# Setup and input blocks of a graph kernel put into one stage: x loaded once into eight slots, the skip added in place, ReLU on GpSimd

## The chip, the core and the metric

The kernel runs on one core of a Trainium2 chip. A core has five engines with queues of their own: TensorE (PE; its weight loads are PEld), VectorE (DVE), ScalarE (ACT), GpSimd (POOL) and SyncE (SP), which here only issues transfers; 16 DMA engines carry these. The metric is the time of one execution on the device in microseconds (us), median of several.

## The reference

Two graph layers over 6250 nodes and 106250 edges (sorted by destination), each behind a layer norm and a ReLU, each with a residual; the second consists of two attention layers. What the change touches is the front of the first one, which needs no edges:

```python
h = jnp.maximum(_layernorm(x, axis=-1), 0.0)
x = x + _L0_gnn_ref(h, node_vec1, src, dst, ...)
...
    s0 = x0 @ W_sc0 * z * inv_m
    s1 = jnp.einsum('nuc,uv->nvc', x1, W_sc1) * z[:, :, None] * inv_m
    h0 = x0 @ W_lin1_0 * z * inv_m
    h1 = jnp.einsum('nuc,uv->nvc', x1, W_lin1_1) * z[:, :, None] * inv_m
```

For every node (256 features, 64 scalar ones and 64 vectors of three) it makes normalized and rectified features, from them the rows h0, h1 that the edges gather later, and x plus a constant times s0, s1, the skip, to which the edges' sums are added later. z is one factor per node.

## The kernel before

Four stages follow each other, with a barrier of all engines between two: setup_stage, input_stage, conv_stage (the edges of the first layer) and gat_stage twice (the attention layers).

setup_stage loads weights, indices and edge data, builds constants on GpSimd, and computes on VectorE a table of steps for the later stages: counts per group of edges (L351 to L373), three passes over parts of the table (L395 to L408), flags of edges (L412 to L422). The table goes to DRAM and comes back in another layout (L266 to L278), the flags go out to DRAM, and a last piece of the table is worked out from what came back (L445 to L455).

input_stage works on 26 blocks (NPB) of 256 nodes; a block is a tile of 128 partitions by two rows of 256 features, 256 KB. Per block: SyncE loads x into one of four slots (L590) and x once more into a second set of slots (L595); VectorE takes mean and variance (statistics, L542 and L546); ScalarE the root (L553); VectorE the reciprocal and the shift (L559, L562); ScalarE normalizes and rectifies in four operations (hidden, L655 and L657); TensorE transposes the result in four parts (transposes, L686); ScalarE copies it out of PSUM (L665); TensorE multiplies by the weights in eight matmuls (products, L698); VectorE adds the half of the result that belongs to the skip, times z, to the second copy of x (skip, four operations, L634 and L636); ScalarE writes the other half, times z, to a tile of rows (L673); SyncE stores both (L600, L602). GpSimd only zeroes the array of node sums, once (L615).

Each engine has the same parts in an order that in_order writes out: pass t does each part for the block t minus its lag. The lags set how far the blocks' chains overlap:

```python
in_order(sp, (-3, load), (0, load_skip), (2, store))
in_order(dve, (0, scales), (-1, statistics), (2, skip))
in_order(act, (0, hidden), (-1, sd), (1, copy_hT), (2, rows))
in_order(pe, (0, transposes), (1, products))
```

Of the kernel before, what the change touches and what calls it, by code (L numbers as in the profile page):

```python
# [18 lines left out]
F32 = mybir.dt.float32  # L19
# [5 lines left out]
P = 128  # L25
N = 6250
E = 106250
D = 256
# [131 lines left out]
def setup_stage(nc, m):  # L160
    io = m.io
    with ExitStack() as ctx:
        def sb(name, shape, dt=F32):
            return ctx.enter_context(nc.sbuf_tensor(name, shape, dt))

        def sem(name):
            return m.sems.enter_context(nc.semaphore(name))

        free = [0]

        def part(parts, width, dt=F32):
            a = m.scratch[0:parts, free[0]:free[0] + width]
            free[0] += width
            assert free[0] <= SCRATCH
            return a if dt == F32 else a.bitcast(dt)

        ends = part(1, 2 * NG, I32)
# [4 lines left out]
        widest = part(1, NG)  # L182
        wide = part(1, NG)
        span = part(1, NG, I32)
        span7 = part(1, NG, I32)
        span5 = part(1, NG, I32)
        wins = part(1, NG)
        ones_row = part(1, NG)
        incl = part(1, NG)
# [5 lines left out]
        hit = part(VP, QV * NG)  # L195
        step = part(VP, QV * 7)
        step_i = part(VP, QV * 3, I32)
# [11 lines left out]
        att = part(P, 4 * D)  # L209
        att_w = part(P, 2 * D)  # L210
        ps_rows = ctx.enter_context(nc.psum_tensor("ps_rows", [P, 512], F32))
        ps_first = ctx.enter_context(nc.psum_tensor("ps_first", [P, 512], F32))

        s_ends = sem("su_ends")
        s_edges = sem("su_edges")
        s_dstrows = sem("su_dstrows")
        s_w = sem("su_weights")
        s_zero = sem("su_zeroed")
        s_pool = sem("su_pool")
        s_dve = sem("su_dve")  # L220
        s_first = sem("su_first_broadcast")
        s_bc = sem("su_rows_broadcast")
        s_tab = sem("su_table_stored")
        s_tabback = sem("su_table_loaded")
        s_flags = sem("su_flags_stored")

        loads = [0]
        block = ctx.enter_context(nc.Block())

        @block.sync  # L230
        def _(sp):
            sp.dma_start(ends, io["dst_ends"]).then_inc(s_ends, 16)
            sp.dma_start(first_i, io["dst_t"][0:1, :]).then_inc(s_ends, 16)
# [23 lines left out]
            for l in range(2):  # L257
# [3 lines left out]
                todo.append((att[:, (2 * l + 1) * D:(2 * l + 2) * D], io[f"ar{l}"].partition_broadcast(P)))  # L261
            for dst, src in todo:
                sp.dma_start(dst, src).then_inc(s_w, 16)
            loads[0] = len(todo)

            sp.wait_ge(s_dve, TABLE_DONE)  # L266
            for q in range(QV):
# [1651 lines left out]
```

## Time and profile before

| | |
|---|---|
| median of three runs | 3570.8 us (3570.21 to 3576.61) |
| the profiled execution: its time, its span | 3563.53 us, 3561.6 us |
| busy share of the span | PE 82%, POOL 71%, DVE 67%, ACT 37% |
| setup stage, to its barrier | 0 to 44.26 us |
| input stage, with its barriers | 44.26 to 145.85 us |
| granted TensorE clock, mean | 0.653 |

The span is the profiled stretch inside the execution; the time includes some 2 us around it. Clock 1.00 is 2.4 GHz and 0.50 is 1.2 GHz. The row of shares is an average over stages with different limits.

### The profile page before, as it was taken

Reading aid. Unit: us, or ns where it says so; the run is one execution under the profiler, and the core shown is the slowest. Engines: PE = TensorE matmul, PEld = TensorE weight load, DVE = VectorE, ACT = ScalarE, POOL = GpSimd, SP = SyncE. Lnnn points to the kernel's source line nnn. Section 1 sums busy time; section 2 is a strip of 40 time slices with the busy share of each in tenths; the row PEclk is TensorE's granted clock in tenths of the full one; section 3 lists DMA queues with packets and bytes.
Section 4 is the critical chain, followed back from the end, with each engine's and each line's share of the span. In section 5 each row is a group of like instructions: output and inputs, shape, how many; then the busy total and the mean of one; then the engine's idle time right before and its main releaser. Section 6 shows DMA issues by size and latency. Waiting matters only on the chain. (4 is left out here: it accounts for less than half of the span.)

```text
span 3561.6 us, 105041 instructions
## 1 busy us (share of the span) xinstructions
PE 2924.3 (82%) x33900; PEld 2181.8 (61%) x33901; DVE 2374.0 (67%) x7260; ACT 1316.7 (37%) x4738; POOL 2538.0 (71%) x2519
## 2 busy tenths in 40 slices
PE   3788888888888758989898989875888888888886
PEld 2455555555555546767677777754666666666665
DVE  6587778787777736666666666654666666666665
ACT  3633333333333224444444444432333333333332
POOL 3277777777777647777777777746777777777773
PEclk9898899999898855555555555555555555555555
DMA  6644444444444334444444444433444444444442
GB/s 198 220 131 131 127 128 134 127 131 127 130 129 128 117 91 124 126 128 124 124 124 125 124 126 127 124 87 110 123 121 122 121 121 123 125 127 122 122 122 84
DMA packets 259185, 450.20 MB, mean 126 GB/s; under 512 B 83953, under 2 KB 162357, under 8 KB 259007
## 3 DMA queue, kind: packets, MB, share of 16 engines
q0 software_dynamic: 119808, 334.13, 33.4%
q1 hardware_dynamic: 139327, 115.47, 10.6%
q8 instruction: 23, 0.38, 0.0%
q14 instruction: 27, 0.22, 0.0%
HBM read 389.29 MB, written 60.10 MB: 126 GB/s over the span
## 5 line engine op out<-in xcount | busy, mean ns | idle before, releaser
L1465 POOL DMA_INDIRECT nodes<-z_rows,scratch x1664 | 1675.5, 1007 | 610.3 <-issue 481.9
L961 POOL DMA_INDIRECT scratch<-h_rows,scratch x832 | 830.8, 999 | 328.7 <-issue 308.6
L1542 PE MATMUL ge_part<-nodes,scratch 128*32 128x64 f32 x13312 | 444.1, 311 | 30.6 <-DVE scratch L1725 27.5
L1437 ACT COPY scratch<-ge_part 128x260 f32<-128x260 f32 x208 | 78.1, 375 | 960.8 <-PE ge_part L1547 960.8
L1542 PEld LDWEIGHTS ge_part<-nodes,scratch 128*32 128x32 f32 x13312 | 345.8, 166 | 68.3 <-DVE scratch L1725 41.6
L1099 DVE TENSOR_TENSOR nodes<-ce_w,scratch 128x768 f32<-128x768 f32 x416 | 377.0, 948 | 0.0
L1005 PE MATMUL ce_part<-nodes,scratch 128*32 128x128 f32 (+1 forms) x6656 | 314.2, 337 | 76.0 <-DVE nodes L1099 76.0
L1432 ACT ACTIVATE scratch<-scratch 128x32 f32<-128x32 f32 x1664 | 375.3, 309 | 0.1
L985 PE MATMUL ce_w<-fc_sb,scratch 64*128 64x256 f32 x1664 | 268.1, 446 | 97.5 <-ACT scratch L892 97.5
L1725 DVE TENSOR_TENSOR scratch<-scratch 128x256 f32<-128x256 f32 x624 | 242.0, 415 | 143.1 <-ACT ge_fac L1423 99.9
L1005 PEld LDWEIGHTS ce_part<-nodes,scratch 128*32 128x32 f32 x6656 | 201.6, 122 | 184.4 <-DVE nodes L1099 94.6
L985 PEld LDWEIGHTS ce_w<-fc_sb,scratch 64*128 64x128 f32 x1664 | 164.2, 211 | 224.8 <-issue 195.0
L1556 PE MATMUL ge_sum<-scratch 128*128 128x128 f32 x832 | 248.1, 452 | 0.0
L1678 DVE TENSOR_TENSOR scratch<-nodes,ge_er 128x32 f32<-128x32 f32 x208 | 38.7, 186 | 307.2 <-DMA nodes<-z_rows,scratch 307.1
L1487 PE MATMUL ge_hotT<-scratch 128*128 128x4 f32 x416 | 119.6, 358 | 145.5 <-DVE scratch L744 145.5
L1527 PEld LDWEIGHTS ge_sum<-ge_fac,lane_sel 36*128 36x128 f32 x832 | 187.2, 311 | 63.8 <-issue 55.8
L924 ACT COPY nodes<-ce_part 128x512 f32<-128x512 f32 x104 | 60.9, 585 | 436.0 <-PE ce_part L1005 427.6
L1097 DVE TENSOR_TENSOR nodes<-ce_w,scratch 128x512 f32<-128x512 f32 x208 | 143.3, 689 | 106.8 <-DMA scratch<-h_rows,scratch 92.7
L1494 PE MATMUL ge_er<-scratch 128*128 128x16 f32 x832 | 212.4, 376 | 1.1 <-ACT scratch L1396 1.1
L1487 PEld LDWEIGHTS ge_hotT<-scratch 128*128 128x128 f32 x416 | 106.2, 315 | 161.3 <-issue 111.4
L1527 PE MATMUL ge_sum<-ge_fac,lane_sel 36*128 36x1 f32 x832 | 204.8, 347 | 0.0
L1688 DVE TENSOR_TENSOR_SCAN scratch<-scratch,ge_eT 36x128 f32<-36x128 f32 x208 | 98.1, 472 | 148.9 <-PE ge_eT L1500 148.9
(217 smaller groups left out, 5502.1 us busy)
## 6 DMA issues: line engine op xcount, KB each, us to landing
nodes<-z_rows,scratch POOLq DMA_INDIRECT x1664
nodes<-hT SPq DMA_DIRECT2D x56, 256.0 KB
scratch<-x SPq DMA_DIRECT2D x52, 256.0 KB, 3.2
scratch<-h_rows,scratch POOLq DMA_INDIRECT x832
z_rows<-scratch SPq DMA_DIRECT2D x28, 264.0 KB
z_rows<-nodes SPq DMA_DIRECT2D x28, 264.0 KB
nodes<-x_skip SPq DMA_DIRECT2D x28, 256.0 KB, 3.0
x_rows<-nodes SPq DMA_DIRECT2D x28, 256.0 KB
```

Source lines behind the costliest of these rows:

```text
L961: nc.gpsimd.indirect_dma_start(xg[u][:, i * D:(i + 1) * D], None, m.h_rows, bass.IndirectOffsetOnAxis(ap=idx[r][:, k:k + 1], axis=0)).then ...
L985: ins = nc.tensor.matmul(ps_w[q][:, 2 * half + a, :, :].rearrange("p k f -> p (k f)"), hidT[u][rows, col:col + P], m.fc1[rows, :], start=T ...
L1005: ins = nc.tensor.matmul(here, hots[u][:, at:at + TW], these, start=(q == 0 and c == 0), stop=(q == 1), skip_group_check=True)
L1099: ins = V.tensor_tensor(out[:, :, 1 + 3 * k:4 + 3 * k, :], w[:, :, 2 + k:3 + k, :].broadcast_to([P, UNIT, 3, MUL]), x[:, :, 1:4, :], ALU.mult)
L1432: ins = nc.scalar.activation(weighted(k, h), one_hot(r, k), ACT.Copy, scale=ex[u][:, h * (G + 1) + k:h * (G + 1) + k + 1])
L1465: nc.gpsimd.indirect_dma_start(zg[r][:, k * ZW:(k + 1) * ZW], None, m.z_rows[layer], bass.IndirectOffsetOnAxis(ap=idx[r][:, k:k + 1], axis ...
L1487: nc.tensor.matmul(ps_er4, selT, erw[r], start=True, stop=True).then_inc(er4_ps, 1)
L1494: ins = nc.tensor.matmul(ps_er[:, q * W:(q + 1) * W], hotT[:, q * P:(q + 1) * P], er4, start=(q == 0), stop=True, skip_group_check=True)
L1527: nc.tensor.matmul(ps_sum[u][:, FAC + c:FAC + c + 1], m.lane_sel[:, c * P:(c + 1) * P], fac[u][:, :], start=(c == 0), stop=True, skip_grou ...
L1542: ins = nc.tensor.matmul(ps_part[j * TW:(j + 1) * TW, h * HF:(h + 1) * HF], weighted(k, h), zg[r][:, k * ZW + h * HF:k * ZW + (h + 1) * HF ...
L1556: nc.tensor.matmul(ps_sum[u][:, c * NW:(c + 1) * NW], sums[:, c * P:(c + 1) * P], pick[u], start=False, stop=True, skip_group_check=True)
L1725: return V.tensor_tensor(out, one.broadcast_to([P, NB // 2, HEADS, TW]), by.broadcast_to([P, NB // 2, HEADS, TW]), ALU.mult)
```

## The change

setup_stage, input_stage and their barrier become one front_stage with the same 26 blocks. x is loaded once per block into one of eight slots, with two neighbouring rows on a partition (pairs_of); the skip is added into that slot and stored from it. ReLU moves to GpSimd: with the mean subtracted alone, since the positive factor 1/deviation can be multiplied in later; scales now makes the products of z and that factor (b.rz), which skip and rows use. skip and rows count their two halves t separately. GpSimd zeroes the node sums in 26 pieces, one behind each block's ReLU. Setup's operations stand between the blocks: on VectorE step_counts ahead of block 1's statistics, node_places, table, edge_flags and others in rounds 2, 3, 4, 8 and 16; on SyncE the weights and tables ahead of a block's store. table does the three passes at once, on operands three times as wide. The sums of weights for the attention move from VectorE to TensorE (rounds 13 to 16). The order of each engine is now the loop over n that is written out in it, without in_order's lags. conv_stage and gat_stage are unchanged.

```diff
+PAIRS = 2 * D
+X_SLOTS = 8
+ROW_SLOTS = 3
...
+def pairs_of(t, n):
+    return t[n * PB:(n + 1) * PB, :].rearrange("(p t) d -> p (t d)", t=2)
...
+def front_stage(nc, m):
...
+        b.x = [part(P, PAIRS) for _ in range(X_SLOTS)]
+        b.h = [part(P, PAIRS) for _ in range(2)]
+        b.hT = [part(P, 2 * PB) for _ in range(2)]
+        b.rows = [part(P, PAIRS) for _ in range(ROW_SLOTS)]
...
+            def load(n):
+                r = n % X_SLOTS
+                if n >= X_SLOTS:
+                    sp.wait_ge(st_skip[r], 16 * (n // X_SLOTS))
+                sp.dma_start(b.x[r], pairs_of(io["x"], n)).then_inc(x_in[r], 16)
...
+            def between(n):
+                lo, hi = slice(0, MUL), slice(MUL, 2 * MUL)
+                if n == 0:
+                    line_rows()
...
+                elif n == 7:
+                    table_out()
...
+                elif n == 11:
+                    table_in()
...
+                elif n in range(14, 14 + HEADS):
+                    flags_out(n - 14)
...
+            def store(n):
+                sp.wait_ge(s_rows, 2 * n + 2)
+                r = n % ROW_SLOTS
+                sp.dma_start(pairs_of(m.h_rows, n), b.rows[r]).then_inc(st_rows[r], 16)
+                sp.wait_ge(s_skip, 2 * n + 2)
+                r = n % X_SLOTS
+                sp.dma_start(pairs_of(m.x_skip, n), b.x[r]).then_inc(st_skip[r], 16)
+            load(0)
+            load(1)
+            sp.dma_start(m.nvec[:, 0:NT], io["nvec_t"]).then_inc(s_nvec, 16)
             sp.dma_start(ends, io["dst_ends"]).then_inc(s_ends, 16)
             sp.dma_start(first_i, io["dst_t"][0:1, :]).then_inc(s_ends, 16)
...
+            load(2)
+            first_layer()
+            for n in range(3, X_SLOTS):
+                load(n)
+            for n in range(NPB):
+                between(n)
+                store(n)
+                if X_SLOTS <= n + 6 < NPB:
+                    load(n + 6)
...
+            def zero(n):
+                nc.gpsimd.memset(m.nodes[:, n * 4 * PB:(n + 1) * 4 * PB], 0.0)
+            def hidden(n):
+                u = n % 2
+                x, h = tile(b.x[n % X_SLOTS]), tile(b.h[u])
+                pool.wait_ge(s_mv, n + 1)
+                if n >= 2:
+                    pool.wait_ge(s_pT, n - 1)
+                for t in range(2):
+                    mean = b.mv[u][:, 2 * t:2 * t + 1]
+                    nc.gpsimd.tensor_scalar(h[:, t, 0:MUL], x[:, t, 0:MUL], mean, 0.0, ALU.subtract, ALU.max)
+                    ins = nc.gpsimd.tensor_scalar(h[:, t, MUL:D].rearrange("p (c v) -> p c v", c=3),
+                                                  x[:, t, MUL:D].rearrange("p (v c) -> p c v", c=3), mean, 0.0, ALU.subtract, ALU.max)
+                ins.then_inc(s_h, 1)
...
+            counters()
+            for n in range(NPB + 0):
+                if n < NPB:
+                    hidden(n)
+                if n == 1:
+                    lanes()
+                elif n == 2:
+                    heads()
+                elif n == 12:
+                    attention()
+                if n < NPB:
+                    zero(n)
...
-            in_order(sp, (-3, load), (0, load_skip), (2, store))
...
-            in_order(dve, (0, scales), (-1, statistics), (2, skip))
...
-            in_order(act, (0, hidden), (-1, sd), (1, copy_hT), (2, rows))
...
+            def transposes(n):
+                h = tile(b.h[n % 2])
...
+            def products(n):
+                u = n % 2
...
                 pe.wait_ge(s_hT, n + 1)
...
                 for t in range(2):
+                    if n >= 2:
+                        pe.wait_ge(s_rows, 2 * (n - 2) + t + 1)
...
-            in_order(pe, (0, transposes), (1, products))
+                    ins.then_inc(s_pO, 1)
+            pair_scales()
+            for n in range(NPB + 1):
+                if n < NPB:
+                    transposes(n)
+                if n >= 1:
+                    products(n - 1)
...
+            def statistics(n):
+                u = n % 2
+                dve.wait_ge(x_in[n % X_SLOTS], 16 * (n // X_SLOTS + 1))
+                x = tile(b.x[n % X_SLOTS])
+                for t in range(2):
+                    ins = V.bn_stats(b.stat[u][:, 6 * t:6 * t + 6], x[:, t, :])
+                ins.then_inc(s_bn, 1)
+                dve.wait_ge(s_bn, n + 1)
+                for t in range(2):
+                    ins = V.bn_aggr(b.mv[u][:, 2 * t:2 * t + 2], b.stat[u][:, 6 * t:6 * t + 6])
+                ins.then_inc(s_mv, 1)
+            def scales(n):
+                u = n % 2
+                dve.wait_ge(s_sd, n + 1)
+                V.reciprocal(b.rs[u], b.sd[u]).then_inc(s_rs, 1)
+                dve.wait_ge(s_rs, n + 1)
+                z = m.nvec[:, NT + 4 * n:NT + 4 * n + 4].rearrange("p (k t) -> p k t", k=2)
+                V.tensor_tensor(b.rz[n % 4].rearrange("p (k t) -> p k t", k=2), z,
+                                b.rs[u].rearrange("p (o t) -> p o t", o=1).broadcast_to([P, 2, 2]), ALU.mult).then_inc(s_rz, 1)
...
+            def skip(n, t):
+                dve.wait_ge(s_pO, 2 * n + t + 1)
+                dve.wait_ge(s_rz, n + 1)
+                sk = tile(b.x[n % X_SLOTS])
+                zc = b.rz[n % 4][:, 2 + t:3 + t]
+                V.scalar_tensor_tensor(sk[:, t, 0:MUL], pO[n % 2][t][:, D:D + MUL], zc, sk[:, t, 0:MUL], ALU.mult, ALU.add)
+                V.scalar_tensor_tensor(
+                    sk[:, t, MUL:D].rearrange("p (v c) -> p v c", c=3),
+                    pO[n % 2][t][:, D + MUL:2 * D].rearrange("p (c v) -> p v c", c=3), zc,
+                    sk[:, t, MUL:D].rearrange("p (v c) -> p v c", c=3), ALU.mult, ALU.add).then_inc(s_skip, 1)
...
+            for n in range(NPB + 2):
+                if n == 1:
+                    pair_scales()
+                    step_counts()
+                if n >= 2:
+                    skip(n - 2, 0)
+                    skip(n - 2, 1)
+                if n < NPB:
+                    statistics(n)
+                if 1 <= n <= NPB:
+                    scales(n - 1)
+                if n == 2:
+                    node_places()
+                elif n == 3:
+                    table()
+                elif n == 4:
+                    edge_flags()
+                elif n == 8:
+                    lane_places()
+                    second_weights()
+                elif n == 16:
+                    block_places()
...
+            for n in range(NPB + 2):
+                if n < NPB:
+                    deviation(n)
+                    copy_hT(n)
+                if 1 <= n <= NPB:
+                    rows(n - 1, 0)
+                    rows(n - 1, 1)
```

The first place is one pass of VectorE in the steady part. Before (in_pO is the result of the products, in_x_in and in_skip_in the loads, in_sd the root):

```order
L559 RECIPROCAL scratch<-scratch 128x2 [waits in_sd]
L562 SCALAR_TENSOR_TENSOR scratch<-scratch 128x2 [waits in_rs]
L542 BN_STATS scratch<-scratch 128x6 [waits in_x_in0]
L542 BN_STATS scratch<-scratch 128x6
L546 BN_AGGR scratch<-scratch 128x2 [waits in_bn]
L546 BN_AGGR scratch<-scratch 128x2
L634 SCALAR_TENSOR_TENSOR scratch<-in_pO,nvec,scratch 128x64 [waits in_skip_in1,in_pO]
L636 SCALAR_TENSOR_TENSOR scratch<-in_pO,nvec,scratch 128x192
L634 SCALAR_TENSOR_TENSOR scratch<-in_pO,nvec,scratch 128x64
L636 SCALAR_TENSOR_TENSOR scratch<-in_pO,nvec,scratch 128x192
```

In the change (fr_pO, fr_x_in and fr_sd are the same things, fr_rz the factors):

```order
L584 SCALAR_TENSOR_TENSOR nodes<-fr_pO,scratch,nodes 128x64 [waits fr_rz,fr_pO]
L585 SCALAR_TENSOR_TENSOR nodes<-fr_pO,scratch,nodes 128x192
L584 SCALAR_TENSOR_TENSOR nodes<-fr_pO,scratch,nodes 128x64 [waits fr_rz,fr_pO]
L585 SCALAR_TENSOR_TENSOR nodes<-fr_pO,scratch,nodes 128x192
L562 BN_STATS scratch<-nodes 128x6 [waits fr_x_in7]
L562 BN_STATS scratch<-nodes 128x6
L566 BN_AGGR scratch<-scratch 128x2 [waits fr_bn]
L566 BN_AGGR scratch<-scratch 128x2
L572 RECIPROCAL scratch<-scratch 128x2 [waits fr_sd]
L575 TENSOR_TENSOR scratch<-nvec,scratch 128x4 [waits fr_rs]
```

Before, a pass does scales, then the statistics of the next block, then the four operations of skip for the block three behind that; now the four operations of skip come first, each half behind its own products, then the statistics of the block two ahead of theirs, then scales.

The second place is the ReLU of one block and what stands behind it on its engine. Before, on ScalarE (in_nm is the shift of scales, in_strows the store of an earlier block's rows):

```order
L655 ACTIVATE scratch<-scratch 128x64 [waits in_nm]
L657 ACTIVATE scratch<-scratch 128x64x3
L655 ACTIVATE scratch<-scratch 128x64
L657 ACTIVATE scratch<-scratch 128x64x3
L553 ACTIVATE scratch<-scratch,eps 128x2 [waits in_mv]
L665 COPY scratch<-in_pT 128x512 [waits in_pT]
L673 ACTIVATE scratch<-in_pO,nvec 128x256 [waits in_strows0,in_skip]
```

In the change, on GpSimd (fr_mv is the end of the statistics, fr_pT the transposes of the block two before):

```order
L441 TENSOR_SCALAR nodes<-nodes,scratch 128x64 [waits fr_pT,fr_mv]
L442 TENSOR_SCALAR nodes<-nodes,scratch 128x192
L441 TENSOR_SCALAR nodes<-nodes,scratch 128x64
L442 TENSOR_SCALAR nodes<-nodes,scratch 128x192
L430 MEMSET nodes 128x1024
```

The four operations moved to GpSimd, wait for the statistics in place of the shift, and have the zeroing of one piece behind them. TensorE's order within a round is the same in both: the transposes of a block, then the products of the block before it.

## Rows read from the trace of the kernel before

**Rows 1.** Stages: stretch, length, busy of PE, PEld, DVE, ACT, POOL, clock, DMA, GB/s

```profile
0.00:44.26 44.26, 3.15 (x4) 1.01 (x5) 28.38 (x111) 0.02 (x1) 3.83 (x22) 1.00 0.51 148
44.26:145.85 101.59, 68.16 (x312) 50.46 (x312) 60.17 (x261) 81.48 (x209) 27.84 (x1) 0.99 0.84 269
145.85:1250.00 1104.15, 922.22 (x10104) 602.85 (x10104) 864.51 (x1466) 352.36 (x938) 830.80 (x832) 0.89 0.43 127
```

**Rows 2.** TensorE by stretch: length, busy (instructions), granted clock, DMA share, GB/s

```profile
80.00:130.00 50.00, 37.97 (x181) 1.00 0.97 308
139.32:143.80 4.48, 0.00 (x0) 0.98 0.69 233
1130.00:1133.50 3.50, 1.92 (x10) 1.00 0.42 104
1133.50:1136.90 3.40, 3.39 (x38) 0.50 0.56 176
```

**Rows 3.** Timeline of one block of the input stage: start, length, engine, line, operation

```profile
125.44 0.66 PE L686 MATMUL in_pT<-ident,scratch 128*128 128x128 f32 x4 [0.49 <-ACT scratch L657]
...
125.71 0.41 DVE L636 SCALAR_TENSOR_TENSOR scratch<-in_pO,nvec,scratch 128x192 f32<-128x192 f32 x1
...
125.97 1.99 PE L698 MATMUL in_pO<-lin_sb,scratch 128*128 128x256 f32 x8
...
126.03 0.16 DVE L559 RECIPROCAL scratch<-scratch 128x2 f32<-128x2 f32 x1
...
126.30 0.74 DVE L542 BATCH_NORM_STATS2 scratch<-scratch 128x6 f32<-128x256 f32 x2
...
127.20 0.25 DVE L546 BATCH_NORM_AGGREGATE scratch<-scratch 128x2 f32<-128x6 f32 x2 [0.15 <-DVE scratch L542]
...
128.00 0.28 DVE L634 SCALAR_TENSOR_TENSOR scratch<-in_pO,nvec,scratch 128x64 f32<-128x64 f32 x1 [0.56 <-PE in_pO L698]
...
128.20 0.41 DVE L636 SCALAR_TENSOR_TENSOR scratch<-in_pO,nvec,scratch 128x192 f32<-128x192 f32 x1
```

**Rows 4.** Timeline of TensorE at the beginning of the input stage

```profile
53.58 1.12 PE L686 MATMUL in_pT<-ident,scratch 128*128 128x128 f32 x4 [1.23 <-ACT scratch L657]
...
54.48 3.62 PE L698 MATMUL in_pO<-lin_sb,scratch 128*128 128x256 f32 x8
...
58.54 1.89 PE L698 MATMUL in_pO<-lin_sb,scratch 128*128 128x256 f32 x8
```

**Rows 5.** Timeline of GpSimd in setup, and its one operation in the input stage

```profile
1.77 0.28 POOL L296 TENSOR_SCALAR_AFFINE_SELECT ident<-ident 128x128 f32<-128x128 f32 x1 [0.25 <-POOL headsel L294]
...
3.06 0.41 POOL L309 TENSOR_SCALAR_AFFINE_SELECT lane_sel<-lane_sel 36x256 f32<-36x256 f32 x1
...
44.26 27.84 POOL L615 MEMSET nodes<- 128x33280 f32 x1 [39.66 <-POOLq L162]
```

**Rows 6.** Timeline of setup's issues and VectorE's chain, and the input stage's first load

```profile
0.74 0.35 SPq L232 DMA_DIRECT2D scratch<-dst_ends  x1
...
3.14 0.66 DVE L351 CAST scratch<-scratch 1x416 f32<-1x416 int32 x1
...
8.82 0.16 DVE L373 TENSOR_SCALAR nsteps<-scratch 1x2 int32<-1x2 int32 x1
...
12.18 0.33 DVE L395 TENSOR_SCALAR scratch<-ps_rows,scratch 108x104 f32<-108x104 f32 x1
...
21.08 1.23 DVE L412 TENSOR_TENSOR scratch<-scratch 104x1024 f32<-104x1024 int32 x1
...
44.64 1.94 SPq L590 DMA_DIRECT2D scratch<-x  x4
...
47.40 0.75 DVE L542 BATCH_NORM_STATS2 scratch<-scratch 128x6 f32<-128x256 f32 x2 [7.69 <-DMA scratch<-x]
```

**Rows 7.** Timeline of the last block's addition and the convolution's first instruction

```profile
139.32 0.28 DVE L634 SCALAR_TENSOR_TENSOR scratch<-in_pO,nvec,scratch 128x64 f32<-128x64 f32 x1 [0.60 <-PE in_pO L698]
...
145.85 0.06 DVE L1190 MEMSET scratch<- 128x1 f32 x1 [5.40 <-PEq L568]
```

More of the change, by code:

```diff
@@ L181, in setup_stage @@
         spans = part(1, NB * NG)
[L182 to L189, printed above, removed]
+        widest, wide, wins, ones_row, incl = [part(1, NG) for _ in range(5)]
+        span, span7, span5 = [part(1, NG, I32) for _ in range(3)]
         rows3 = part(1, 3 * NG)
@@ L282, in _ @@
-            for h in range(HEADS):
-                sp.dma_start(by_head[h], flags).then_inc(s_flags, 16)
-            sp.dma_start(m.run_flags, runs).then_inc(s_flags, 16)
+            load(2)
[7 more added lines that the diff above has]
+                    load(n + 6)
             sp.wait_ge(s_tabback, 64)
@@ new lines, in heads, with attention @@
+            def heads():
+                nc.gpsimd.memset(head_of, 0.0).then_inc(s_heads, 1)
+                pool.wait_ge(s_heads, 1)
+                for half in range(2):
+                    for c in range(2):
+                        at = c * HEADS + 2 * c + half
+                        ins = nc.gpsimd.memset(head_of[half * MUL:half * MUL + MUL, at:at + 1], 1.0)
+                    ins.then_inc(s_heads, 1)
+                    pool.wait_ge(s_heads, half + 2)
+            def attention():
+                pool.wait_ge(s_w, 16 * WEIGHTS)
+                nc.gpsimd.tensor_tensor(
+                    att_sel.rearrange("p (a c h) -> p a c h", a=4, c=2),
+                    att_col.rearrange("p (a c o) -> p a c o", a=4, o=1).broadcast_to([P, 4, 2, HEADS]),
+                    head_of.rearrange("p (o c h) -> p o c h", o=1, c=2).broadcast_to([P, 4, 2, HEADS]),
+                    ALU.mult).then_inc(s_sel, 1)
@@ new lines, in att_terms @@
+            def att_terms(l):
+                pe.wait_ge(s_att_wT, l + 1)
+                pe.wait_ge(s_sel, 1)
+                terms = att_sel.rearrange("p (l k c h) -> p l k c h", l=2, k=2, c=2)
+                for o in range(2):
+                    for c in range(2):
+                        at = (2 * l + o) * 2 * HEADS
+                        out = ps_rows[:, at:at + 2 * HEADS].rearrange("p (k h) -> p k h", k=2)
+                        ins = nc.tensor.matmul(out, wT[:, c * D + o * P:c * D + (o + 1) * P], terms[:, l, :, c, :],
+                                               start=(c == 0), stop=(c == 1), skip_group_check=True)
+                ins.then_inc(s_att, 1)
@@ L343, in _ @@
+            V.memset(m.lin1[:], 0.0)
+            V.memset(m.fc0[:], 0.0).then_inc(s_zero, 1)
             V.memset(m.eps[:], EPS)
-            V.memset(runs, LOW)
-            V.memset(flags, 0.0)
             V.memset(m.tab[:, VT:VT + 1], SPARE)
@@ L443, in _ @@
-            dve.wait_ge(s_tabback, 64)
-            block, first, lead = [m.tab[:, 3 * VT + 1 + k * QT:3 * VT + 1 + (k + 1) * QT] for k in range(3)]
-            done(V.tensor_scalar(final_i, m.tab[:, VT + 1:2 * VT + 1:4], PB.bit_length() - 1, None, ALU.arith_shift_right))
-            done(V.tensor_scalar(final, final_i, float(REAL - 1), None, ALU.min))
-            V.memset(done_by[:, 0:1], 0.0)
-            V.memset(quad_ones, 1.0)
-            done(V.memset(final[:, 0:1], 0.0))
-            done(V.tensor_tensor_scan(done_by[:, 1:QT + 1], quad_ones, final, 0.0, ALU.add, ALU.min))
@@ L1866, in build @@
         m = allocate(nc, ctx, io)
[L1867 to L1868 removed]
+        front_stage(nc, m)
         with nc.cleanup_on_exit():
```

701 lines of the change are left out of this document (331 added, 370 removed).

## The prediction

> **What bounds the kernel now.** I read the stages first, as busy time of each engine in a stretch [rows 1]. The program is four stages in a row with a barrier between them: setup (to 44.26 us), input (to 145.85), convolution (to about 1250) and two attention layers. The change touches the first two. The convolution issues 832 gathers from GpSimd in 1104 us, one every 1.33 us, and neither it nor the attention layers change by an instruction; so the question is only when the convolution's first instruction starts, 145.85 us before. Every microsecond there moves the end by one.
>
> Next I read the input stage itself. Between 80 and 130 us its DMA engines are busy 0.97 of the time at 308 GB/s while TensorE is busy 38 of 50 us [rows 2]. Four transfers of 256 KB per block (x twice, two stores) are 1.05 MB, or 3.4 us at that rate; 26 blocks between the first statistics at 47.40 [rows 6] and the last block's addition at 139.32 [rows 7] took 3.5 us each. So the input stage runs at the pace of its transfers, and setup in front of it is VectorE's chain of small dependent operations and then a table that goes out to DRAM and back.
>
> **What the change takes away.** The second load of x goes: three transfers per block, 0.79 MB, 2.6 us at the same rate. The barrier and the 44 us in front of it go from the path, because setup's operations now stand between blocks. ScalarE, busy 81 of the stage's 102 us [rows 1], loses four ReLU operations per block to GpSimd; I count that at nothing, since it was not what set the pace. The zeroing of the node array is cut into 26 pieces of 1024 columns, about 0.86 us each by the 27.84 us for 33280 [rows 5]; each follows its block's ReLU on GpSimd while TensorE and VectorE work, so it costs nothing unless ReLU plus zeroing come to more than a block's period. SyncE has fewer transfers of x and only waits for landings of blocks long stored; loads run six blocks ahead. If that cover failed, a load's 2.8 us [rows 6] would come onto the path.
>
> **What the change adds: a chain through four engines in every block.** In the kernel before, a pass of VectorE takes the statistics of block t+1 ahead of the addition of block t-2, and ReLU waits only for these statistics, so the blocks' chains overlap three deep. In the new order VectorE does, in round n, the two additions of block n-2, then the statistics of block n, and waits in its queue order. The additions wait for the products of n-2; TensorE issues those products behind the transposes of n-1; these wait for GpSimd's ReLU of n-1; and that waits for the statistics of n-1, one round earlier on VectorE. One round is therefore the whole chain, with nothing overlapped: addition, statistics, ReLU, transposes, products, addition.
>
> Its length, from rows of one block [rows 3]. Products end to the first instruction of the addition 0.04 (127.96 to 128.00); to its second 0.20; from there to the next VectorE instruction 0.32 (125.71 to 126.03); statistics to their end 1.15 (126.30 to 127.45): 1.71 together. GpSimd's start after another engine: 0.25, its idle time behind a semaphore [rows 5]. ReLU itself: H. TensorE's start 0.05. Transposes to the first product 0.53, eight products 1.99. That is 4.53 + H at the full clock. With the additions split in two halves the first half hides beside the second four products, and I have counted only the second.
>
> H is four GpSimd tensor_scalar operations, two of 64 and two of 192 columns, which the trace of before does not show. The nearest rows are one-pass operations of GpSimd: 0.28 us for 128 columns and 0.41 for 256 [rows 5], 0.13 per 128 columns on a base of 0.15; that gives 0.215 and 0.345, so H = 1.12. Below, at the memset's 0.84 ns per column and no base, 512 columns make 0.43; above, with the rows' rate doubled for the 192-column reads that step over three elements, 1.8. I take 1.12, the value of the rows that are nearest in kind and size. The Trainium skill, GPSIMD Engine Reference, section Performance pitfalls for Q7 kernels, speaks against this edit: it gives about 2.9 cycles per element instead of 1.9 for reads whose step is over 8 bytes, and these step 12 bytes. An estimate by its 1.2 GHz is 1.13 us of element time alone, against the 0.43 of the memset's row, and it would lengthen the sum by some 12 us; no run here shows it yet.
>
> **TensorE's clock.** The products took 3.62 us at the start of the stage and 1.89 a block later [rows 4], the same instructions at 1.2 and at 2.4 GHz; at the low level the transposes reach the first product after 0.90 (53.58 to 54.48). In rows 80 to 130 TensorE is busy 0.76 of the time and keeps 1.00 [rows 2]. In the convolution a stretch with 1.92 of 3.5 us busy (0.55) ends in a fall to 0.50, which lasted through the next 3.39 busy microseconds of 3.40 [rows 2]; after the last product of the input stage it fell as well, 4.5 us idle. In the new round at the full clock TensorE works 2.5 us of 5.65 in one piece and stands still for 3.1: more like the convolution's stretch that ended in a fall than like the input stage. At the low level a round is 4.53 + 0.37 + 1.63 + 1.12 = 7.65 us with 4.5 us of work in one piece, behind which the clock may come back for a round, as it did behind that stretch. I choose four rounds in five at the low level: 0.8 x 7.65 + 0.2 x 5.65 = 7.25 us.
>
> **The sum.** Start: first issue 0.74, load of x 2.76, statistics 1.15 [rows 6, 3], some 1.4 for the node factors (an estimate: their load is third in the queue), then the step counts, 5.84 us from 3.14 to 8.98 [rows 6], which stand ahead of block 1's statistics: these end at 13.0. Then 24 rounds, 174.0. The table of steps, three passes in 8.9 us before (12.18 to 21.08) [rows 6], stands once between two blocks with wider operations, beside some 3 us in which VectorE waits anyway; the flags and the node places fit there too: 2 us for what sticks out, with 0 and 5 as bounds. Tail behind block 25's statistics: 0.25 + 1.12 + 0.05 + 0.90 + twice 3.62, then 6.53 from the last products to the convolution as before (139.32 to 145.85) [rows 7]: 16.1 at the low level, 12.5 at the high one, 15.4 in the mixture. Together 13.0 + 174.0 + 2 + 15.4 = 204.4 against 145.85: 58.5 us later. The profiled execution took 3563.53, the median of the three shown 3570.8; 7 us apart, which is about what a measurement of this kernel can tell from no change (0.2%, 7.1 us). On its own time the sum is 3622, on the median 3629.
>
> **Rivals.** The full clock holds (0.25). Then a round is 5.65 and the front end 13.0 + 135.6 + 2 + 12.5 = 163.1, 17 us later: 3588. For it: the input stage before kept 1.00 throughout, and an idle stretch of 4.5 us was needed after its last product. Against it: the convolution's row above. The Trainium skill, TensorE: Matmul & The Clock Gate, section "HAM oscillation — how this bites in real kernels", tells of a loop whose bursts are parted by waits and where every burst starts slow. By that every round would be a low one: 13.0 + 183.6 + 2 + 16.1 = 214.7, 69 us later, 3640.
>
> Not slower (0.07): GpSimd works at the memset's rate, H = 0.43, its start costs nothing, and the clock holds. A round is then 1.71 + 0.43 + 0.05 + 0.53 + 1.99 = 4.71, and the front end 13.0 + 113.0 + 11.5 = 137.5, 8 us earlier: 3562. The point where it turns is a round of about 4.9 us at the full clock. The transfers alone would allow 2.6 us per round and put the convolution at about 90 us; the order of the queues leaves no way to that pace. For this rival: the memset's row. Against it: every other GpSimd row has a base of over 0.1 us.
>
> GpSimd far slower than any row here (0.04): H = 3, a round of 9.1, 45 us more than forecast, 3674.
>
> **How the numbers follow.** Forecast, the serial round mostly at 1.2 GHz: 0.64, 3629; its own bounds are H from 0.8 to 1.8. The range runs from the rival with the full clock at its middle, 3588, to the low clock in every round with H = 1.8: a round of 8.33, front end 13.0 + 199.9 + 3 + 16.8 = 232.7, 87 us later, 3658. That leaves out the not-slower case, half of the full-clock case at most and the slow GpSimd, under 0.2 together. Faster by over 0.2%: 0.04, from the rival with the cheap ReLU. Within 0.2%: 0.06, the rest of it and the short end of the full-clock case. Slower: 0.90.
>
> **What would show it.** In the changed profile, the first convolution instruction near 204 us; 24 equal rounds of about 7 us; the longest wait of VectorE in front of the addition, released by the products; TensorE idle in front of the transposes, released by GpSimd's ReLU of 1.1 us; a DMA share well under 0.97, near 0.4; the products of eight at 3.6 us more often than at 2.0, with a clock near 0.6. ScalarE and GpSimd are idle more than half of the stage. Later stages keep their lengths. I am wrong if rounds come at under 5 us, if VectorE's wait sits elsewhere (loads of x, the table), or if the convolution's length moves with its start.

## The result and the profile after

The changed kernel takes 3672.1 us (median of 8, 3667.7 to 3676.6) beside 3570.5 us of the kernel before (8 runs of the same chip): a ratio of 1.028, interval 1.0272 to 1.0294. That is 102 us slower where 58.5 were forecast, and above the range (3588 to 3658). The profiled execution took 3671.58, its span is 3669.7.

I read the stretches first, with the columns of [rows 1]. The first is the whole front end up to the convolution's first instruction, then two pieces of its steady part.

```profile
0.00:248.40 248.40, 118.96 (x348) 89.39 (x349) 79.28 (x336) 49.89 (x110) 107.85 (x160) 0.67 0.32 107
60.00:120.00 60.00, 28.70 (x81) 21.53 (x82) 14.64 (x65) 11.73 (x26) 27.27 (x36) 0.62 0.35 114
120.00:180.00 60.00, 31.87 (x101) 25.00 (x99) 18.27 (x81) 13.29 (x31) 25.21 (x33) 0.67 0.43 149
```

No engine is busy much over half of the time, the DMA engines 0.35 to 0.43 (0.97 before, [rows 2]), and the granted clock is 0.62 to 0.67. Nothing is at its limit, so a chain must set the pace. The timeline of one round shows it (start, length, engine, line, as in [rows 3, 4]; in square brackets the engine's idle time ahead of the instruction and who ended it):

```profile
100.27 3.62 PE L528 MATMUL fr_pO<-lin_sb,nodes 128*128 128x256 f32 x8
...
103.93 0.28 DVE L584 SCALAR_TENSOR_TENSOR nodes<-fr_pO,scratch,nodes 128x64 f32<-128x64 f32 x1 [1.10 <-PE fr_pO L528]
104.13 0.41 DVE L585 SCALAR_TENSOR_TENSOR nodes<-fr_pO,scratch,nodes 128x192 f32<-128x192 f32 x1
104.46 0.74 DVE L562 BATCH_NORM_STATS2 scratch<-nodes 128x6 f32<-128x256 f32 x2
...
105.24 0.25 DVE L566 BATCH_NORM_AGGREGATE scratch<-scratch 128x2 f32<-128x6 f32 x2
...
105.58 0.53 POOL L441 TENSOR_SCALAR nodes<-nodes,scratch 128x64 f32<-128x64 f32 x1 [5.38 <-DVE scratch L566]
...
106.08 1.01 POOL L442 TENSOR_SCALAR nodes<-nodes,scratch 128x192 f32<-128x192 f32 x1
107.07 0.49 POOL L441 TENSOR_SCALAR nodes<-nodes,scratch 128x64 f32<-128x64 f32 x1
107.54 1.01 POOL L442 TENSOR_SCALAR nodes<-nodes,scratch 128x192 f32<-128x192 f32 x1
108.50 0.95 POOL L430 MEMSET nodes<- 128x1024 f32 x1
...
108.61 1.11 PE L513 MATMUL fr_pT<-ident,nodes 128*128 128x128 f32 x4 [4.72 <-POOL nodes L442]
...
111.47 0.28 DVE L584 SCALAR_TENSOR_TENSOR nodes<-fr_pO,scratch,nodes 128x64 f32<-128x64 f32 x1 [5.74 <-PE fr_pO L528]
```

Each piece begins where the one before ends: products, addition, statistics, ReLU (105.58 to 108.55), transposes, and again VectorE waiting 5.74 us for the products. The grouped rows of the front end from block 1's statistics on give the same for all these blocks (count, busy us, mean ns of one, then the idle time ahead and who ended it):

```profile
L442 POOL TENSOR_SCALAR nodes<-nodes,scratch 128x192 f32<-128x192 f32 x50 | 51.3, 1025 | 0.0
L441 POOL TENSOR_SCALAR nodes<-nodes,scratch 128x64 f32<-128x64 f32 x50 | 26.9, 537 | 126.0 <-DVE scratch L566 126.0
...
L513 PE MATMUL fr_pT<-ident,nodes 128*128 128x128 f32 x100 | 27.9, 434 | 116.6 <-POOL nodes L442 116.6
...
L584 DVE SCALAR_TENSOR_TENSOR nodes<-fr_pO,scratch,nodes 128x64 f32<-128x64 f32 x52 | 14.7, 284 | 156.9 <-PE fr_pO L528 150.4 <-issue 6.5
```

From VectorE's timeline come the first and last round and the convolution's start (as in [rows 6, 7]):

```profile
11.96 0.73 DVE L562 BATCH_NORM_STATS2 scratch<-nodes 128x6 f32<-128x256 f32 x2
...
231.54 0.74 DVE L562 BATCH_NORM_STATS2 scratch<-nodes 128x6 f32<-128x256 f32 x2
...
248.40 0.06 DVE L1281 MEMSET scratch<- 128x1 f32 x1 [5.04 <-PEq L185]
```

Twenty-four rounds between 11.96 and 231.54 are 9.15 us each, and the convolution starts 102.55 us later than before (145.85, [rows 7]), which is about the whole loss.

### The profile page after: what moved, and what is told of

Read it like the earlier page. It is cut to its first block and busy times, and to the rows that moved or that the text cites. A ratio compares the mean times of both kernels' runs of the same rounds, so it can differ in the third digit from the quotient of the medians.

```text
span 3669.7 us, 104786 instructions
## 1 busy us (share of the span) xinstructions
PE 2977.4 (81%) x33932; PEld 2224.4 (61%) x33933; DVE 2361.9 (64%) x7224; ACT 1284.7 (35%) x4638; POOL 2617.8 (71%) x2656
```

## The experiments

Theory A of the expectations is that the serial chain through the engines sets the pace; its rivals put the loss elsewhere (loads, clock). Beyond that stands the question what made its rounds 9.15 us instead of 7.25: the price of GpSimd's columns (E, F) or TensorE's clock (C, D). "First gather" below is GpSimd's first gather of the convolution in the profiled execution: 147.64 us before, 250.17 changed. The kernel before, run again beside each experiment, stood at 3570.6 to 3572.6 us.

**The order alone.** The statistics of block n now stand ahead of the addition of n-3 in VectorE's loop; ScalarE's loop follows, the small tiles get four to six slots, and two of setup's pieces (lane_places and second_weights) go from round 8 to 12. ReLU stays on GpSimd.

```diff
-            for n in range(NPB + 2):
+            for n in range(NPB + 3):
...
-                if n >= 2:
-                    skip(n - 2, 0)
-                    skip(n - 2, 1)
                 if n < NPB:
                     statistics(n)
                 if 1 <= n <= NPB:
                     scales(n - 1)
+                if n >= 3:
+                    skip(n - 3, 0)
+                    skip(n - 3, 1)
```

> ReLU stays on GpSimd; on VectorE the statistics of block n and the factors of n-1 come ahead of the additions, which are those of block n-3, and ScalarE's copies and rows lag in step (small buffers get four to six slots). Theory A (nothing overlaps in the new order): the rounds overlap and run at GpSimd's own pace, ReLU 2.97 plus zeroing 0.95 plus a start, 4.0 us; the convolution starts near 126, median near 3550. Rival B (TensorE's low clock sets the pace): a round costs transposes and products at the low level, 4.6 us, start near 140 and the clock at 0.50 to 0.65. Rival C (GpSimd's work is the bound in any order): rounds stay at 9.

Measured: 3555.1 us, ratio to the kernel before 0.9965 (0.9951 to 0.9978), first gather 131.33. A stretch (columns as above):

```profile
60.00:90.00 30.00, 20.98 (x112) 16.92 (x111) 21.86 (x88) 12.87 (x35) 28.28 (x38) 0.98 0.84 284
```

The timeline of GpSimd, from one block's first ReLU operation to the next block's:

```profile
92.39 0.49 POOL L441 TENSOR_SCALAR nodes<-nodes,scratch 128x64 f32<-128x64 f32 x1
...
95.30 0.95 POOL L430 MEMSET nodes<- 128x1024 f32 x1
...
96.22 0.50 POOL L441 TENSOR_SCALAR nodes<-nodes,scratch 128x64 f32<-128x64 f32 x1
```

The round falls from 9.15 to 3.83 us with the same operations, and GpSimd, busy 28.3 of 30 us, becomes the bound. VectorE now waits for the next x in some rounds (1.60 us at 97.49), but GpSimd's ReLU stands idle for only 1.9 us in all between 40 and 110 us. The order is the cause: 117 us of the median hang on it. The clock comes back by itself, to 0.98.

**ReLU on VectorE, order as changed.**

```diff
-                    nc.gpsimd.tensor_scalar(h[:, t, 0:MUL], x[:, t, 0:MUL], mean, 0.0, ALU.subtract, ALU.max)
+                    V.tensor_scalar(h[:, t, 0:MUL], x[:, t, 0:MUL], mean, 0.0, ALU.subtract, ALU.max)
...
                 if n < NPB:
                     statistics(n)
+                    hidden(n)
```

> The four ReLU operations of a block go from GpSimd to VectorE, behind the statistics; order and everything else as in the change. Theory A (the round is one serial chain and GpSimd's 2.97 us of ReLU is a term of it): the term becomes about 1.0 us (four operations between VectorE's 0.16 for 128 packed columns and 0.41 for 192), the round goes from 9.15 to about 7.1 us, the convolution starts near 197 instead of 248.4, median near 3621. Rival B (what counts is TensorE's low clock, not GpSimd): the round falls by more than the term only if the clock holds at 1.00; if the clock stays near 0.65 and ReLU does not count, the time stays near 3672. Rival C (GpSimd is the bound by its own work): with its work gone the rounds go to VectorE's pace, about 3.5 us, convolution start near 110.

Measured: 3635.1 us (1.0187, 1.0172 to 1.0203), first gather 202.19. One ReLU on VectorE and the next engine's start:

```profile
92.30 0.25 DVE L582 TENSOR_SCALAR nodes<-nodes,scratch 128x64 f32<-128x64 f32 x1
92.46 0.46 DVE L583 TENSOR_SCALAR nodes<-nodes,scratch 128x192 f32<-128x192 f32 x1
92.84 0.25 DVE L582 TENSOR_SCALAR nodes<-nodes,scratch 128x64 f32<-128x64 f32 x1
93.00 0.46 DVE L583 TENSOR_SCALAR nodes<-nodes,scratch 128x192 f32<-128x192 f32 x1
...
93.52 1.11 PE L497 MATMUL fr_pT<-ident,nodes 128*128 128x128 f32 x4 [2.85 <-DVE nodes L583]
```

ReLU takes 1.16 us here, about the H that was forecast for GpSimd, and 24 rounds from block 1's statistics (20.89) take 6.91 us each, where the forecast's 7.25 without GpSimd's start of 0.25 is 7.0. So the model of the round held, and GpSimd's price is what it lacked: 37 us by the medians.

That the time is within 6 us of the forecast's 3629, and 14 above the expectation's 3621, is partly chance, for this kernel pays something else as well. GpSimd's zeroing no longer stands behind a ReLU and runs ahead in long stretches, and block 1's statistics end at 21.91 instead of 12.98, behind two small operations that last as long as such a stretch:

```profile
8.94 8.96 POOL L430 MEMSET nodes<- 128x1024 f32 x10
...
9.20 8.76 DVE L603 TENSOR_SCALAR scratch<-scratch 1x104 int32<-1x104 int32 x1
```

In the changed kernel the same operation took 0.20 us. Without these 8.9 us, an estimate from this one trace, the price would be some 46 us instead of 37, and the time 3626.

**What GpSimd charges for.** Three kernels keep the change and alter the four operations: the 192 columns read in sequence instead of every third, so that the features come out in another order; one maximum with a constant, which leaves out the subtraction of the mean; and two operations with constants for one half, one with a pointer (an operand read per partition) for the other, both without that subtraction.

```diff
-                    ins = nc.gpsimd.tensor_scalar(h[:, t, MUL:D].rearrange("p (c v) -> p c v", c=3),
-                                                  x[:, t, MUL:D].rearrange("p (v c) -> p c v", c=3), mean, 0.0, ALU.subtract, ALU.max)
+                    ins = nc.gpsimd.tensor_scalar(h[:, t, MUL:D],
+                                                  x[:, t, MUL:D], mean, 0.0, ALU.subtract, ALU.max)
```

```diff
-                    nc.gpsimd.tensor_scalar(h[:, t, 0:MUL], x[:, t, 0:MUL], mean, 0.0, ALU.subtract, ALU.max)
+                    nc.gpsimd.tensor_scalar(h[:, t, 0:MUL], x[:, t, 0:MUL], 0.0, None, ALU.max)
...
```

```diff
+                nc.gpsimd.tensor_scalar(h[:, 0, 0:MUL], x[:, 0, 0:MUL], 0.0, 0.0, ALU.subtract, ALU.max)
...
+                nc.gpsimd.tensor_scalar(h[:, 1, 0:MUL], x[:, 1, 0:MUL], mean, None, ALU.max)
...
```

> The two 192-column ReLU operations read and write their columns in the order in which they lie, without the step over three elements; the features come out in another order (the computation is changed in that). Theory S (the 12-byte step of the read is what makes ReLU dear): 1.01 us becomes 0.68 or less, ReLU of a block 2.3 or less, rounds 0.6 us or more shorter, some 16 us in all. Theory E (GpSimd pays for every column about 4 ns whatever the step, by the difference of 1.01 and 0.50 for 128 columns): 1.01 stays and so does the time, near 3672.

> The four ReLU operations on GpSimd become one maximum with a constant each; the subtraction of the mean is left out. It asks what makes a column cost 4 ns. Theory E (a column of a GpSimd operation costs what its element costs, whatever is done with it): 64 columns stay at 0.50 us, 192 columns at 1.01 us, and the first gather stays within 3 us of 250 us. Theory F (the second operation, or the operand read from a pointer for each partition, is what is dear, and the cheap rows of the trace before, 0.28 us for 128 columns, are the price of a single operation): 64 columns near 0.25 us and 192 columns near 0.5 us; the ReLU falls from 3.0 to about 1.5 us, the round to about 7.6 us, the first gather to about 213 us and the time to about 3636 us.

> The two halves of a block's ReLU on GpSimd get different forms (the subtraction of the mean is left out in both): the first 128 rows two operations with constants (subtract 0, maximum with 0), the second 128 rows one maximum with an operand read through a pointer for each partition. In the changed kernel, with both, 64 columns took 0.54 us and 192 took 1.02 us; with one operation and a constant (e5_one_op) 0.38 and 0.77 us. Theory F1 (the second operation is what costs the difference): first half 0.54 and 1.02 us, second half 0.38 and 0.77 us. Theory F2 (the pointer is what costs it): first half 0.38 and 0.77 us, second half 0.54 and 1.02 us. In both the ReLU takes 2.7 us and the first gather comes at about 240 us.

GpSimd's groups of the steady part, with the sequential read:

```profile
L442 POOL TENSOR_SCALAR nodes<-nodes,scratch 128x192 f32<-128x192 f32 x40 | 37.0, 924 | 0.0
L441 POOL TENSOR_SCALAR nodes<-nodes,scratch 128x64 f32<-128x64 f32 x40 | 20.7, 517 | 102.8 <-DVE scratch L566 102.8
```

With one operation and a constant:

```profile
L442 POOL TENSOR_SCALAR nodes<-nodes 128x192 f32<-128x192 f32 x40 | 30.8, 770 | 0.0
...
L441 POOL TENSOR_SCALAR nodes<-nodes 128x64 f32<-128x64 f32 x40 | 15.3, 381 | 103.0 <-DVE scratch L566 103.0
```

With the split forms (L440 and L441 two constants, L443 and L444 a pointer):

```profile
L441 POOL TENSOR_SCALAR nodes<-nodes 128x192 f32<-128x192 f32 x20 | 18.7, 937 | 0.0
L444 POOL TENSOR_SCALAR nodes<-nodes,scratch 128x192 f32<-128x192 f32 x20 | 16.9, 843 | 0.0
L443 POOL TENSOR_SCALAR nodes<-nodes,scratch 128x64 f32<-128x64 f32 x20 | 9.0, 450 | 0.0
L440 POOL TENSOR_SCALAR nodes<-nodes 128x64 f32<-128x64 f32 x19 | 8.7, 459 | 95.1 <-DVE scratch L568 95.1
```

The barest operation takes 0.381 us for 64 columns and 0.770 for 192. A second operation adds 0.08 and 0.17, the pointer 0.07 and 0.07, and these parts add up to the change's price (0.53 and 1.01; 0.54 and 1.03 in its rows). Neither of the pure theories F1 and F2 holds: both parts cost something, and neither is the main part. That is the columns: (0.770 - 0.381) / 128 = 3.0 ns each in the barest form, three times the 1.0 ns per column of the rows that the forecast took ((0.41 - 0.28) / 128, [rows 5]). This form still has the step over three elements in its 192 columns. In the full form the step costs 0.10 us of 1.03, and read in sequence the columns are 3.2 ns each ((0.924 - 0.517) / 128); in the barest form no run takes it away. The Trainium skill, GPSIMD Engine Reference, section Performance pitfalls for Q7 kernels, gives half as much again for such a step; here it is a tenth, and the measurement decides. The three were run once each: 3668.5, 3657.3 and 3662.0 us; first gathers 243.81, 229.46 and 236.29. The one-operation kernel saves 2 x 0.16 + 2 x 0.26 = 0.82 us per block (both sizes, two of each), 20 over 24 rounds, and its first gather comes 20.7 earlier.

**TensorE's clock.** Extra products into an unused piece of PSUM behind the products of 17 of the 24 rounds, 16 of them and then 7.

```diff
+            def filler():
+                for k in range(7):
+                    nc.tensor.matmul(ps_first[:, 0:256], m.ident[:, :], m.lin1[:, 0, :], start=True, stop=True,
+                                     skip_group_check=True)
...
+                if 4 <= n <= 11 or 17 <= n < NPB:
+                    filler()
```

> TensorE does sixteen more matmuls of 256 columns behind the products in 17 of the rounds (4 to 11 and 17 to 25), into a PSUM bank that nobody reads then; the waits of all others stay. Theory A with the clock as its second term: these matmuls take 3.5 to 4 us at 2.4 GHz and fit into the 4.8 us in which TensorE waits, the clock holds at 1.00, products take 1.99 and not 3.62, a round is 7.3 instead of 9.15, some 32 us less, median near 3640. If the clock is nothing, or the matmuls stay at the low level, they take 6.9 us, more than the wait, and the time rises by about 17 times 2 us. Rival B (the clock is the whole loss): rounds fall below 5 us.

> The filler of e6_filler cut from 16 to 7 extra products per round (17 of the 24 rounds), so that it ends before the ReLU does. Theory C (the slow TensorE clock is the second term of the loss: products 3.1 to 3.6 us instead of 1.9, transposes 1.1 instead of 0.6): at full clock the 14 extra instructions take 3.1 us of the 4.7 us in which TensorE waits; the granted clock rises to 0.9 or more in those stretches, products fall to 1.9 us, rounds from 9.15 to about 7.3 us, the first gather comes some 25 to 32 us earlier (218 to 225 us) and the median falls to 3640 to 3650. Theory D (what sets the round does not pass through TensorE's clock, or the shorter filler does not lift the clock): 3672 or more, since the filler then takes 6.2 us at the low clock and delays the transposes by about 1.5 us in each of 17 rounds (up to 3697).

Sixteen: 3684.0 us (1.0318, 1.0302 to 1.0333), first gather 257.94, where 3640 was expected. One call is two instructions in the trace, so the sixteen take 7.07 us and not 3.5 to 4:

```profile
95.19 7.07 PE L510 MATMUL fr_first<-lin_sb,ident 128*128 128x256 f32 x32
...
99.01 1.02 POOL L442 TENSOR_SCALAR nodes<-nodes,scratch 128x192 f32<-128x192 f32 x1
...
102.10 0.60 PE L518 MATMUL fr_pT<-ident,nodes 128*128 128x128 f32 x4
```

In the rounds with filler TensorE is busy throughout, at clock 1.00, but the transposes queue behind the filler, 2.1 us past the ReLU's end, and a round takes 9.07 us, no better than before. Of the 7.8 us by which the first gather is late, 6.0 lie behind the last block's statistics, where the last filler stands ahead of that block's products. Seven: 3645.3 us (1.0209, 1.0193 to 1.0225), first gather 219.75. Stretches of the second, with filler, without, with:

```profile
60.00:90.00 30.00, 22.89 (x112) 19.15 (x113) 10.19 (x44) 7.88 (x17) 16.64 (x22) 1.00 0.44 144
120.00:150.00 30.00, 18.70 (x64) 15.73 (x64) 9.41 (x43) 6.67 (x16) 11.88 (x16) 0.61 0.37 129
150.00:180.00 30.00, 23.19 (x112) 19.33 (x112) 10.34 (x45) 8.00 (x18) 15.51 (x20) 1.00 0.37 122
```

And one of its rounds, from transposes to transposes 7.11 us:

```profile
162.49 0.66 PE L518 MATMUL fr_pT<-ident,nodes 128*128 128x128 f32 x4 [1.71 <-POOL nodes L442]
162.99 1.89 PE L533 MATMUL fr_pO<-lin_sb,nodes 128*128 128x256 f32 x8
...
164.72 3.19 PE L510 MATMUL fr_first<-lin_sb,ident 128*128 128x256 f32 x14
...
169.60 0.66 PE L518 MATMUL fr_pT<-ident,nodes 128*128 128x128 f32 x4 [1.70 <-POOL nodes L442]
```

Work that nobody needs makes the kernel 27 us faster, because it brings the clock back: products 1.89 us instead of 3.62.

**Both terms away.** ReLU on VectorE and six extra products in the same 17 rounds.

> The ReLU on VectorE as in e1_relu_vector, and 6 extra products in 17 of the 24 rounds as in e7_filler_short: both terms of the loss are taken away, the order of the chain stays. If the round is the serial chain with these two terms, the two gains add: e1_relu_vector brought the first gather 48 us forward and e7_filler_short 30 us, so 250 - 48 - 30 = 172 us here (give or take 6), rounds with filler near 5.9 us, a median of 3592 to 3612, which is still slower than the kernel before. If the two are the same loss counted twice (the clock low only because of the ReLU's wait, or the reverse), the first gather stays at 195 to 202 us and the time near 3630.

Measured: 3610.8 us (1.0102, 1.0084 to 1.0120), 61 us under the changed kernel where 37 + 27 = 64 would be the sum; the median lies at the top of the range expected. The profiled execution, 3615 us, the slowest of the four, has its first gather at 191.22, 59 us earlier than the changed kernel where 48 + 30 = 78 would be the sum, and 13 behind what was expected at the latest. One round in it takes 18.57 us between rounds of 5.2, and here too VectorE's instructions end with a stretch of GpSimd's zeroing:

```profile
61.35 12.56 POOL L430 MEMSET nodes<- 128x1024 f32 x14
61.48 12.47 DVE L589 TENSOR_SCALAR nodes<-nodes,scratch 128x64 f32<-128x64 f32 x1
...
74.02 1.11 PE L502 MATMUL fr_pT<-ident,nodes 128*128 128x128 f32 x4 [12.13 <-DVE nodes L590]
```

The same instruction takes 0.25 us a round later. So this round has the missing 13 us; the 8.8 us at the start, as with ReLU on VectorE alone, are in the expectation already. That the zeroing holds VectorE is read from ends that agree to about 0.1 us in two kernels; no run spaces the zeroing out again, and beside the second such stretch of the earlier kernel (63.82 to 76.67) VectorE's longest instruction took 1.63 us, so what decides it stays open. At clock 1.00 the other rounds are 5.23 us, as two additions on VectorE show:

```profile
142.01 0.28 DVE L575 SCALAR_TENSOR_TENSOR nodes<-fr_pO,scratch,nodes 128x64 f32<-128x64 f32 x1 [1.39 <-PE fr_pO L517]
...
147.24 0.28 DVE L575 SCALAR_TENSOR_TENSOR nodes<-fr_pO,scratch,nodes 128x64 f32<-128x64 f32 x1 [1.35 <-PE fr_pO L517]
```

The other theory, one loss counted twice, wanted a time near 3630. By the median and by these rounds the two terms add, in the main.

**The loads saved.** x of blocks 8 to 25 once more into a tile that nobody reads.

```diff
+                if n >= X_SLOTS:
...
+                    sp.dma_start(again, pairs_of(io["x"], n)).then_inc(s_again, 16)
```

> x of blocks 8 to 25 is loaded a second time, into a spare slot that nobody reads, which gives the stage back the 18 loads of 256 KB that the change saves over these blocks. Theory A (the stage is bound by its chain of VectorE, GpSimd and TensorE; its DMA engines are busy 0.2 to 0.4 of the time): no change, within 3 us of 3672, first gather at 248 to 253 us. Theory G (the saved loads are a gain that the loss hides): about 0.85 us for each of 18 loads, 15 us slower, 3687.

Measured: 3675.1 us (1.0291, 1.0275 to 1.0307), first gather 248.34: no change. Loading x once, the change's plainest saving, is worth nothing while the chain sets the pace.

**A faster version.** The new order, and the ReLU of t=1 on VectorE.

```diff
-                for t in range(2):
+                for t in range(1):
...
+                V.tensor_scalar(h[:, 1, 0:MUL], x[:, 1, 0:MUL], mean, 0.0, ALU.subtract, ALU.max)
```

> The statistics run ahead of the addition as in e2_ahead, and the ReLU of a block's second 128 rows moves to VectorE, so GpSimd's work per block halves, from four operations (3.0 us) to two (1.5 us) beside a zeroing of 0.95 us that the next block does not wait for. Theory A (in e2_ahead GpSimd bounds the round at 3.9 us, and nothing else is near): the round falls to what VectorE has to do, two additions with their four operations (2.4 us) and statistics (0.5 us) plus 0.7 us of ReLU, some 3.4 us or less; conv's first gather at 113 to 122 us, a median of 3533 to 3545. Theory B (the loads and stores of x bound the round already, as VectorE's waits of 1.6 us for x in e2_ahead could also be read): the round stays at 3.9 us, conv's first gather stays near 131 us and the median near 3555.

Measured: 3551.1 us (0.9941, 0.9928 to 0.9955), first gather 123.06, the fastest here. Its steady stretch:

```profile
60.00:90.00 30.00, 22.05 (x114) 17.77 (x113) 25.23 (x104) 12.72 (x34) 17.71 (x23) 0.96 0.94 320
```

And VectorE's longest wait for x in it, from its timeline:

```profile
85.39 0.75 DVE L564 BATCH_NORM_STATS2 scratch<-nodes 128x6 f32<-128x256 f32 x2 [3.63 <-DMA nodes<-x]
```

Rounds without such a wait are some 3.15 us with VectorE busy nearly throughout, so theory A holds for them; but the DMA engines are now at 0.94 and x is late in some rounds (3.63 us once), so theory B holds for the rest. The first gather misses A's range by 1 us, the median by 6.

## Why the prediction was wrong

- **What bounds the front end, and the order.** Held. One serial chain per round, VectorE's longest wait ahead of the addition and released by the products, TensorE's ahead of the transposes and released by GpSimd; the new order alone removes it.
- **H, the ReLU on GpSimd: the step that failed.** The prediction took "1.12, the value of the rows that are nearest in kind and size", with 1.8 as its upper bound; measured 2.97. (That is from the first start to the last end; the rows' lengths overlap a little and add up to 3.12.) Those rows are another operation on the same engine, and a column costs three times as much in the barest tensor_scalar and nearly four times ((1.025 - 0.537) / 128 = 3.8 ns) in this one. The bound doubled the price of the strided columns alone, while all columns are dear and the step is not; its 1.8 comes out only with their base doubled too, with the rate alone it is 1.5. The estimate that the prediction draws from the Trainium skill, GPSIMD Engine Reference, section Performance pitfalls for Q7 kernels, adds with the rows' base of 0.15 per operation 15 us (25 x 0.61), not 12.
- **GpSimd's start** was 0.25 in the sum; 105.49 to 105.58 is 0.09.
- **The clock.** Forecast: four rounds in five at the low level. Of 24 products of eight alone in their row of the timeline, 16 took 3.62 us and 8 between 2.82 and 3.26, none 1.89, and the transposes ahead of them took 1.11 or 1.12 in every round: each burst began at the low level, and some regained the high one before their end. That is worse than four in five. The Trainium skill, TensorE: Matmul & The Clock Gate, section "HAM oscillation — how this bites in real kernels", describes such bursts that all start slow, and this trace agrees.
- **Start, table and tail.** Held: block 1's statistics end at 12.98 (13.0 forecast), the table's round is 10.9 us instead of 9.15 (2 us allowed), and the tail from block 25's statistics (232.56) to 248.40 is 15.8, where 15.4 and the missing 1.7 of ReLU and start make 17.1.
- **The sum.** With H and the start as measured it is 204.4 + 25 x (1.85 - 0.16) = 246.7, against 248.40. The rival "GpSimd far slower than any row here", given 0.04, said a round of 9.1 and 3674 us: that is what happened. How close it came is luck in part: its start of GpSimd was 0.16 us too long and its clock 0.2 us per round too good (7.25 + 1.69 = 8.94, measured 9.15), and the two nearly cancel.
- **The loads and the zeroing at nothing.** Held: a second load changes nothing, and the zeroing (0.95 us), one piece behind each ReLU, lies under the transposes and products.
- **Later stages.** The attention layers' first gather moves from 1280.71 to 1388.68, 5.4 us more than the convolution's start; these are two single executions, of which the one before lies 7 us under its median. From the first gather of the convolution to that of the attention layers the twelve profiled executions took 1133.1 to 1141.3 us with the same convolution code (1133.1 before, 1138.5 changed, 1135.2 with the second load of x), so 5.4 is within their spread; the three that begin before 150 us are among the shorter ones (1133.1 to 1135.6), and whether a few us follow the start stays open. The medians differ by 101.6, so the front end explains the loss.

## What to carry to other kernels

Before operations move to another engine, price them by rows of the same operation, not only of the same engine; where there are none, the upper bound has to be far, and a serial chain multiplies it by the number of rounds. In a loop written out by hand, look for the instruction that waits for this round's result in front of one that next round's chain begins with: its place alone was worth 117 us here. With the place left as it was, the engine's price was worth 37 us and the clock 27; these lie within the 117. Here the chain that left TensorE idle also lowered its clock (0.62 to 0.67, 0.98 with the new order), so the same wait was paid twice.

## What was not expected of the hardware

- GpSimd's tensor_scalar on 128 partitions: 0.38 us for 64 and 0.77 for 192 columns with one operation and a constant, 0.54 and 1.03 with two operations and a pointer, beside 0.25 and 0.46 of the latter on VectorE. The Trainium skill, GPSIMD Engine Reference, section Engine selection, calls operations with one input roughly line-rate on GpSimd; here 192 columns take 2.2 times as long as on VectorE, and the measurement decides.
- With VectorE at work beside it (the new order) the same operations on GpSimd took 0.51 and 1.03 us, so they show no slowdown from sharing. VectorE does not always get off so well: beside 10 and 14 pieces of zeroing in one go, single operations of it took 8.76 and 12.47 us instead of 0.20 and 0.25.
- Fourteen matmul instructions that compute nothing of use, 3.19 us per round in 17 rounds, made the kernel 27 us faster.
